# Typed projections of 42 node tiles inside the first attention's loop of a four-layer graph network

### What is the reference?

```python
def _decomp(x, nt, w_comp, w_basis):            # NB = 4 basis matrices
    W = (w_comp @ w_basis).reshape(T, x.shape[-1], -1)
    h_all = jnp.einsum('ni,tio->tno', x, W)
    return h_all[nt, jnp.arange(x.shape[0])]
...
k = _decomp(node_feat, node_type, w_comp_k, w_basis_k).reshape(n, H, DK)
q = _decomp(node_feat, node_type, w_comp_q, w_basis_q).reshape(n, H, DK)
v = _decomp(node_feat, node_type, w_comp_v, w_basis_v).reshape(n, H, DK)
kt = jnp.einsum('nhi,thij->tnhj', k, relation_att)[edge_type, src]
e = (q[dst] * kt).sum(-1) * relation_pri[edge_type] * scale
...
vt = jnp.einsum('nhi,thij->tnhj', v, relation_msg)[edge_type, src]
```

### What does the change do?

The tile loop of the stage between moves into `ThirdNodes` for the first 42 tiles. Tile u is projected in pair m = u + 2 (transpose of the features in the pair's first half, projections, sums and the transposes of k and v in its second), and its relation rows are made in the first half of pair m = u + 3. The PSUM regions `FULL` (the bank that the looked-up scores use) and `UPPER` are shared by all the steps, so relation rows come in five pieces, each with a copy by ScalarE. Queries are kept in the place of the finished tile's accumulators and copied to `q_tab` in the stage between, which keeps seven tiles. The store is issued by the queue that also reloads the spilled rows.

```diff
+            FULL, UPPER = ps[:, 0:512], ps[:, 768:1024]
+            PIECES = ((0, None), (1, 0), (2, None), (1, 1), (3, None))
...
+            def features(self, pe, u):
+                need(pe, self.rows_down, len(self.PIECES) * u - 1)
+                nc.tensor.transpose(self.UPPER[:, 0:P], of_tiles(x_cur, u), ident[:, :]).then_inc(self.x_up, 1)
...
+            def keys_up(self, pe, u):
...
+                pe.wait_ge(self.x_down, u + 1)
+                nc.tensor.matmul(self.FULL, self.xT, basis["k"], start=True, stop=True).then_inc(self.parts_up, 1)
+
+            def values_up(self, pe, u):
+                nc.tensor.matmul(self.UPPER, self.xT, basis["v"][:, 0:256], start=True, stop=True).then_inc(self.parts_up, 1)
+                pe.wait_ge(self.summed, SUMS * u + 4)
+                nc.tensor.matmul(self.UPPER, self.xT, basis["v"][:, 256:512], start=True, stop=True).then_inc(self.parts_up, 1)
+                nc.tensor.matmul(self.FULL, self.xT, basis["q"], start=True, stop=True).then_inc(self.parts_up, 1)
+
+            def raise_kv(self, pe, u):
+                pe.wait_ge(self.summed, SUMS * u + 6)
+                for m in range(2):
+                    last = nc.tensor.transpose(self.UPPER[:, m * P:(m + 1) * P], (self.k, self.v)[m], ident[:, :])
+                last.then_inc(self.kv_up, 1)
+
+            def relation(self, pe, u, i):
...
+                if i >= 2:
+                    pe.wait_ge(self.rows_down, len(self.PIECES) * u + i - 1)
+                g, a = self.PIECES[i]
+                of_g = slice(32 * g, 32 * g + 32)
+                for j, n in enumerate(("att", "msg")):
+                    if a is None or a == j:
+                        out_ap = self.FULL[:, 256 * j:256 * j + 256] if a is None else self.UPPER
+                        last = nc.tensor.matmul(out_ap, self.kv_T[of_g, j], rel[n][of_g, :], start=True, stop=True)
+                last.then_inc(self.rows_up, 1)
...
+            def bases(self, act, u):
...
+                for m in range(3):
+                    act.wait_ge(self.parts_up, 4 * u + (1, 2, 4)[m])
+                    nc.scalar.activation(self.kvq(u, m), self.part_of(m, 0), ACT.Copy, scale=coefficient(u, m, 0)).then_inc(self.based, 1)
...
+            def lower_rows(self, act, u):
+                need(act, self.stored[u % 2], 16 * (u // 2))
+                st = self.st[u % 2].rearrange("p (t a g f) -> p a t g f", t=TN, a=2, g=GROUPS_OF)
+                for i, (g, a) in enumerate(self.PIECES):
+                    act.wait_ge(self.rows_up, len(self.PIECES) * u + i + 1)
...
+                    last.then_inc(self.rows_down, 1)
+
+            def sum_parts(self, dve, u):
+                for m in range(3):
+                    dve.wait_ge(self.based, 3 * u + m + 1)
+                    for q in range(1, NB):
...
+                        nc.vector.scalar_tensor_tensor(self.kvq(u, m), self.part_of(m, q), coefficient(u, m, q), self.kvq(u, m), ALU.mult, ALU.add).then_inc(self.summed, 1)
+
+            def store(self, sp, u):
+                sp.wait_ge(self.rows_down, len(self.PIECES) * (u + 1))
+                number, = numbers(sp, u, 1)
+                sp.dma_start(t3_rows[bass.ds(P * number, P), :, :], self.st[u % 2].rearrange("p (t f) -> p t f", f=2 * D)).then_inc(self.stored[u % 2], 16)
...
             def vector(self, dve, m, b):
+                if b == 1 and 0 <= m - 2 < MADE:
+                    self.sum_parts(dve, m - 2)
                 if b == 0:
+                    if 0 <= m - 3 < MADE:
+                        dve.wait_ge(self.kv_down, m - 2)
                     self.vector_step(dve, m, [(h, t, 1) for h, t in ((4, m - 2), (2, m - 1), (0, m)) if underway(t)])
...
+            def tensor(self, pe, m, b, n):
+                u, v = m - 2, m - 3
+                typed, related = 0 <= u < MADE, 0 <= v < MADE
+                if typed or related:
+                    pe.wait_ge(self.scored, 2 * n + 2)
+                if b == 0:
+                    if related:
+                        self.relation(pe, v, 0)
+                    if underway(m):
+                        self.tensor_step(pe, m, b, 1)
+                    if related:
+                        for i in range(1, len(self.PIECES)):
+                            self.relation(pe, v, i)
+                    if typed:
+                        self.features(pe, u)
+                    if related:
+                        pe.wait_ge(self.rows_down, len(self.PIECES) * (v + 1))
+                else:
+                    if typed:
+                        self.keys_up(pe, u)
+                    if underway(m):
+                        self.tensor_step(pe, m, b, 1)
+                    if typed:
+                        self.values_up(pe, u)
+                        self.raise_kv(pe, u)
+                        pe.wait_ge(self.summed, SUMS * (u + 1))
...
+                made = of_tiles(acc_att, 0, MADE, D + H).rearrange("p (t f) -> p t f", f=D + H)[:, :, 0:D]
+                nc.vector.tensor_copy(tiled(of_tiles(q_tab, 0, MADE)), made).then_inc(q_kept, 1)
```

More of the change, by code:

```diff
@@ L1571, in build, with coefficient, __init__ @@
         convolve("c2", t1, 1, SecondNodes)
+        MADE = NT - GT
+        ST_W = TN * 2 * D
+        MADE_AT = AT_Q + 1024 + 8 * RING * (D + H)
+        SUMS = 3 * (NB - 1)
+        t3_rows = t3.rearrange("(t n) f -> n t f", t=TN)
+        def coefficient(n, m, b):
+            at_c = 4 * NB * n + NB * m + b
+            return node_c[:, at_c:at_c + 1]
         class ThirdNodes:
             FIRST_HALF, TAIL, STEPS = 24, 2 * DONE, 5
-            def __init__(self, sums):
-                self.sums = sums
+            def __init__(self, sums, scored, weights_in, blocks_in, tables):
+                self.sums, self.scored = sums, scored
+                self.weights_in, self.blocks_in, self.tables = weights_in, blocks_in, tables
+                self.x_up, self.x_down, self.parts_up, self.based, self.summed, self.kv_up, self.kv_down, self.rows_up, self.rows_down = (
+                    sem("gat_t_" + n) for n in ("x_up", "x_down", "parts_up", "based", "summed", "kv_up", "kv_down", "rows_up", "rows_down"))
+                self.stored = [sem("gat_t_stored0"), sem("gat_t_stored1")]
+                self.st = [arena[:, MADE_AT + i * ST_W:MADE_AT + (i + 1) * ST_W] for i in range(2)]
+                o = MADE_AT + 2 * ST_W
+                self.xT, self.k, self.v = (arena[:, o + i * D:o + (i + 1) * D] for i in range(3))
+                self.kv_T = arena[:, o + 3 * D:o + 5 * D].rearrange("p (a n) -> p a n", a=2)
+                assert o + 5 * D <= AT_BUF + 4096
                 self.raised, self.lowered, self.stepped, self.a_v, self.r_v, self.x_v = (sem("gat_n_" + n) for n in ("raised", "lowered", "stepped", "a", "r", "x"))
@@ new lines, in keys_up @@
+            def keys_up(self, pe, u):
+                if u == 0:
+                    pe.wait_ge(self.weights_in, 16 * 11)
+                pe.wait_ge(self.x_down, u + 1)
[5 more added lines that the diff above has]
+                nc.tensor.matmul(self.FULL, self.xT, basis["q"], start=True, stop=True).then_inc(self.parts_up, 1)
@@ new lines, in raise_kv @@
+            def raise_kv(self, pe, u):
[4 more added lines that the diff above has]
+            def relation(self, pe, u, i):
+                if u == 0 and i == 0:
+                    pe.wait_ge(self.blocks_in, 16 * 2 * H)
+                    pe.wait_ge(self.tables, 3 * TN + 1 + GROUPS_OF)
+                if i == 0:
+                    pe.wait_ge(self.kv_down, u + 1)
+                if i >= 2:
[7 more added lines that the diff above has]
+                last.then_inc(self.rows_up, 1)
@@ new lines, in features_down @@
+            def features_down(self, act, u):
+                act.wait_ge(self.x_up, u + 1)
+                nc.scalar.activation(self.xT, self.UPPER[:, 0:P], ACT.Copy).then_inc(self.x_down, 1)
+            def bases(self, act, u):
+                if u == 0:
+                    act.wait_ge(self.tables, 3 * TN)
+                for m in range(3):
+                    act.wait_ge(self.parts_up, 4 * u + (1, 2, 4)[m])
+                    nc.scalar.activation(self.kvq(u, m), self.part_of(m, 0), ACT.Copy, scale=coefficient(u, m, 0)).then_inc(self.based, 1)
@@ new lines, in lower_kv @@
+            def lower_kv(self, act, u):
+                act.wait_ge(self.kv_up, u + 1)
+                nc.scalar.activation(self.kv_T, self.UPPER.rearrange("p (a n) -> p a n", a=2), ACT.Copy).then_inc(self.kv_down, 1)
+            def lower_rows(self, act, u):
[3 more added lines that the diff above has]
+                    act.wait_ge(self.rows_up, len(self.PIECES) * u + i + 1)
+                    if a is None:
+                        last = nc.scalar.activation(st[:, :, :, g, :], self.FULL.rearrange("p (a t f) -> p a t f", a=2, t=TN), ACT.Copy)
+                    else:
```

(174 more changed lines are left out.)

15 lines of the change are left out of this document (6 added, 9 removed).

### What does the profiler show before the change?

One profiled execution on the slowest core, in us unless ns is written; L12 is line 12 of the kernel. 1 busy time (PEld: TensorE's weight loads), 2 busy tenths in 40 slices (PEclk: granted clock), 3 DMA queues, 4 the chain that ended last, 5 costly groups with the idle time before them and its releaser, 6 DMA issues. The chain is left out here.

```text
span 7590.8 us, 94731 instructions
## 1 busy us (share of the span) xinstructions
PE 4946.2 (65%) x26906; PEld 3817.6 (50%) x26906; DVE 4681.8 (62%) x12437; ACT 3184.1 (42%) x7393; POOL 4897.2 (65%) x4968
## 2 busy tenths in 40 slices
PE   8999801666675777774355655856665666777774
PEld 6777601455544455553344544435555543565553
DVE  8999801555554577775456666645666556566666
ACT  0222200444443444441244444645665542555553
POOL 0677775777776777774777773047777700777774
PEclk9666655888887888886566666977777777788887
DMA  1333201222223222223566665567777722666665
GB/s 29 78 79 80 61 2 28 53 55 55 55 55 48 52 56 55 56 56 57 160 179 183 181 178 124 190 191 232 232 228 225 219 66 79 217 210 209 206 212 144
DMA packets 793546, 925.17 MB, mean 122 GB/s; under 512 B 115986, under 2 KB 652058, under 8 KB 786138
## 3 DMA queue, kind: packets, MB, share of 16 engines
q0 software_dynamic: 198144, 441.54, 23.1%
q1 hardware_dynamic: 372654, 365.42, 16.1%
q10 hardware_dynamic: 222252, 112.14, 5.1%
HBM read 724.85 MB, written 193.87 MB: 121 GB/s over the span
## 5 line engine op out<-in xcount | busy, mean ns | idle before, releaser
L757 POOL DMA_INDIRECT arena<-t,d_src x2496 | 2452.4, 983 | 914.5 <-issue 756.2
L796 PE MATMUL ps<-arena 128*128 128x128 f32 (+2 forms) x8320 | 1831.2, 382 | 685.7 <-DMA arena<-t,d_src 630.5
L796 PEld LDWEIGHTS ps<-arena 128*128 128x128 f32 x8320 | 1624.5, 263 | 939.8 <-issue 826.1
L805 DVE TENSOR_TENSOR arena<-arena,ps 128x512 f32 (+2 forms) x1040 | 836.1, 804 | 751.8 <-PE ps L796 683.5
L757 POOL DMA_INDIRECT arena<-t,d_typed x832 | 819.9, 985 | 489.2 <-issue 246.9
L721 POOL DMA_INDIRECT d_rec<-arena x784 | 789.0, 1006 | 445.5 <-issue 252.0
L2749 POOL DMA_INDIRECT arena<-t,s_dst x832 | 795.6, 956 | 296.2 <-issue 250.8
L793 PE MATMUL ps<-int_tmp 128*128 128x512 bf16 (+1 forms) x1664 | 564.5, 407 | 493.1 <-DVE arena L805 311.7
L1973 PE MATMUL ps<-arena 128*128 x2496 | 423.1, 305 | 547.0 <-ACT arena L1869 260.4
L1234 PE MATMUL ps<-arena 128*128 128x416 f16 x3328 | 717.8, 366 | 0.0
L1973 PEld LDWEIGHTS ps<-arena 128*128 128x128 f32 (+1 forms) x2496 | 367.1, 211 | 613.2 <-issue 589.0
(11 more groups left out here) (451 smaller groups left out, 8110.2 us busy)
## 6 DMA issues: line engine op xcount, KB each, us to landing
spill<-arena ACTq DMA_DIRECT2D x104, 1024.0 KB
arena<-spill SPq DMA_DIRECT2D x208, 512.0 KB
arena<-d_loT SPq DMA_DIRECT2D x104, 512.0 KB
arena<-s_loT SPq DMA_DIRECT2D x52, 1024.0 KB, 6.2
arena<-key_d SPq DMA_DIRECT2D x98, 512.0 KB
t<-arena SPq DMA_DIRECT2D x49, 1024.0 KB, 4.4
arena<-t,d_src POOLq DMA_INDIRECT x2496
arena<-t,d_typed POOLq DMA_INDIRECT x832
```

The costliest lines, as they stand in the source:

```text
L757: pool.indirect_dma_start(out=rows[r][:, i, :], out_offset=None, in_=table, in_offset=bass.IndirectOffsetOnAxis(ap=idx[:, 8 * n + i:8 * n ...
L796: return nc.tensor.matmul(self.banks[i // 4][:, bass.ds(self.slot[i], self.width)], weights, rows, start=False, stop=False, skip_group_che ...
L805: nc.vector.tensor_tensor(at, at, got, ALU.add).then_inc(self.added, 1)
```

### What were the times without the change?

| | |
|---|---|
| measured time, median of 3 runs | 7583.23 us (7580.5 to 7591.06) |
| profiled execution, time / span | 7592.59 us / 7590.8 us |
| busy share PE / DVE / ACT / POOL | 65% / 62% / 42% / 65% |
| mean granted TensorE clock | 0.761 of full speed |
| first attention's last gather issued | 4645.09 us |
| second attention's first gather issued | 5004.25 us |

### Did it help?

The edit cost 4.1% of the run time.

The changed kernel takes 7900.88 us (median of 8 runs, 7888.26 to 7908.34); beside it the kernel before takes 7587.39 us. The ratio is 1.0412, with an interval of 1.0401 to 1.0424: slower by 313 us. The forecast was slower, by 62 us, and the time lies above the range.

A forecast was written before the change was run, and what follows sets the result against it. GpSimd's gathers pace the first attention's loop, with 5.8 us of slack a pair that the added chains exceed. Loop 198 plus drain 55 less gain 191 is 62 us slower: 7645 us, range 7500 to 7765.

The forecast's parts named there:

- The gain: Stage between the attentions: 42 tiles at 4.69 us removed, 197 us, less 6 us for copying query tiles; net 191 us.
- What bounds the loop: First attention's loop: GpSimd's gathers set 20.8 us a pair; without them about 15 us, so 5.8 us of slack.
- The projections: Second half of a pair: keys, values and queries behind the weighing, TensorE waiting for the last sum; about 9 us added.
- the relation rows at "about 2" us a pair: First half of a pair: five pieces follow the node step for some 4.5 us, of which VectorE loses about 2.
- The sum of it: First attention's loop: 15 + 2 + 9 is 26 us a pair, 5.2 above 20.8, for 38 pairs: 198 us.
- The drain: Behind the last gather: five more pairs at about 21.5 us each instead of 10.4, adding 55 us.
- The strongest way to the other side: First attention: chains overlap the weighing, gathers keep the pace, only the drain grows; about 7447 us; faster had chance 0.29.

### Why the forecast had the right side and a fifth of the size

The main cause of the 313 us is that the first attention's loop, paced by GpSimd's gathers before, is now paced by a chain through TensorE's work in order. A pair of halves takes 33 us instead of 20.8, and the loop from its first to its last gather grew by 408.6 us. With the relation rows (and their stores) left out of the loop a pair took 23.3 us, with the projections left out 24.2 us, with the stores alone left out 32.5 us: two chains of 9.6 and 8.7 us, and next to nothing for the stores' traffic.

- **The gain: right.** Forecast was 191 us from moving 42 tiles out of the stage between the attentions, at 4.69 us a tile less the copy of the queries. Measured, from the stage's first work to the next gather: 244.1 us before, 44.1 after, 200 us. The copy of the queries, put at 6 us, took 2.95 us.

- **What bounds the loop: right in kind.** The forecast said that busy shares mislead, that TensorE runs in order, and that the loop had 5.8 us of slack a pair, so about 15 us of its own without gathers. The runs agree with the 15, if the two parts add: 32.9 less 9.6 less 8.7 is 14.6 us. It was not seen directly, since the gathers hold a pair at 20.8. They agree with the slack too: with one part alone in the loop a pair was only 2.5 us (projections) or 3.4 us (rows) above the 20.8; with both it was 12.1 us above.

- **The projections: nearly right.** About 9 us were forecast to go onto the chain; leaving them out gave back 8.7.

- **The step that failed: the relation rows at "about 2" us a pair.** The forecast saw 4.5 us of pieces behind the node step (the finishing of a later tile, which runs in the same pair), and counted of them only the 2 us that VectorE would lose, with no reason given why the rest would be hidden. Measured, the rows cost 9.6 us. Three things were missing. First, the whole stretch counts: in one pair of the trace after TensorE is held from 4425.50 to 4432.82, 7.3 us from the last weighing to the next look-up, and VectorE, done with its other work, idles 5.16 us of it; with the rows' matmuls writing 64 of their 256 columns and all else kept, a pair lost 2.3 us of matmul and 2.5 us of its length. Second, ScalarE works in order too: while it copies the five pieces, the next half's one-hots and denominators wait behind them, and TensorE stops a second time. With these made first and all work kept, the kernel took 7815.3 us, 86 us less, and a pair 30.4. Third, the forecast named no duration for the rows' matmuls. In the stage between, the sixteen matmul instructions of a tile's rows took 1.15 us at a granted clock of 1.00; in the loop they took 5.5 us on the mean. The clock is a part of that: where it stood at 1.00 throughout, the sixteen took 4.1 us (1.13, 1.86 and 1.12 us from 4460.94 on), and where it stood at 0.50, with ScalarE's order changed, 7.0 us (2.07, 2.90 and 2.07 us from 4412.00 on). TensorE gained no speed from its fuller queue: its mean granted clock in the loop is 0.68 against 0.66 before.

- **The sum of it.** The forecast charged the loop 198 us and it paid 408.6. That is 211 of the 251 us missed.

- **The drain: right in kind, half the size.** The forecast had five pairs behind the last gather, where no gathers hide the added work, at 21.5 us each instead of 10.4: +55 us. Measured +104 (115.0 to 219.2 us). In the trace after, the rows of six tiles begin behind the last gather at 5056.6 us, and the last of them follow one another by 28 to 30 us (5166.1, 5194.3, 5224.2, 5252.4 us). So both the number of pairs and the price of one were too low; the price is about that of a pair in the loop without a softmax window's work (29.5 us from 4412.40 to 4441.88).

- **The strongest way to the other side** was that the chains overlap the weighing and the gathers keep the pace, with about 7447 us. The opposite is in the trace after: GpSimd, the engine that set the pace, is idle for 305.5 of 600 us, 217.3 of them in waits for the spill; before it was idle 140 us, nearly all in gaps of 0.3 us between one gather and the next.

- **A look-alike cause.** GpSimd's longest wait is for the spilled rows' transfer, 217.3 us in 600. Without the stores the traffic fell from 148 to 115 GB/s, the wait stayed at 214.0 us and the kernel at 7898.09 us.

The rows' 1.15 us in the stage between are those of 16 matmul instructions of four row groups, each group with a bank of PSUM (TensorE's output memory) to itself, which run beside one another:

```profile
4848.71 1.15 PE L2425 MATMUL ps<-arena 32*128 32x256 f32 x16
```

In the loop, at the same granted clock, four instructions of one row group alone took 1.13 us. The Trainium skill, "TensorEngine Tiling (Array Packing)", under "Key Properties", says that "Different tiles can execute LdWeights and Matmul in parallel", and under "Gotcha 1: PSUM Pressure" that row tiles write to different banks; the 1.15 us agree with both. In the loop two shared regions are left for the five pieces. No run gave them a bank for each group there, so that the lost overlap comes from the shared regions is argued from the order of the pieces and not shown by itself. What is shown is that the stage's price was that of a place with four banks for the rows and a full clock, and that the loop, with neither, charged another.

### What carries over to other kernels?

Slack in a loop bound by one engine is not the idle time of the others: walk each in-order queue once round the loop with the new work in place, and charge every piece that stands between one iteration's last product and the next one's first. A copy that shares a queue with an operand of the next product delays that product too; work for the next iteration belongs ahead of it. Parts that the slack nearly covers one by one are to be priced together. And price moved work by the resources of the place that it goes to: matmuls that ran four abreast over free banks may run one by one where the banks are taken.

### What did the runs show of the hardware?

A relation matmul of a quarter of the columns (32x64 instead of 32x256, float32) was not four times as short. At a granted clock of 1.00 four instructions with 256 columns took 1.13 us and four with 64 columns 0.65 us; at 0.50 they took 2.07 and 1.11 us. Sixteen with 256 columns, spread over four row groups with a bank each, took 1.15 us at 1.00, as long as four of one row group.

The weighing's speed followed the granted clock. Right after a 3.28 us stop of TensorE in the changed kernel's loop it was 0.50, and the eight product instructions took 2.02 us; late in a busy stretch of the unchanged kernel's drain, at 1.00, the same eight took 1.09 us. In the loop with the rows left out the mean granted clock rose to 0.79, without any other change to TensorE's remaining work.
